# Layer-0 setup reordered and every slot of the issue tables rewritten in a two-layer graph network

## The chip, the cores and the metric

The kernel runs on one core of one Trainium2 chip. The metric is the device time of one execution in microseconds (us), as a median of three runs. The engines are TensorE (PE), VectorE (DVE), ScalarE (ACT), GpSimd (POOL) and SyncE (SP), which here only issues DMAs.

## The reference

Two graph blocks with residuals work on 128 graphs of 128 nodes with 128 features each, in float32.

```
h = relu(layernorm(x))
for l in 0..4:                                   # block 0: gated graph network, five layers
    m   = h @ weight[l];  agg = A^T @ m          # A = (adj != 0), one matrix for each graph
    r, z = sigmoid(...), sigmoid(...);  n = tanh(agg-part + r * (h @ w_hn + b_hn))
    h   = (1 - z) * n + z * h                    # GRU cell with w_ih, w_hh, b_ih, b_hh
x = x + h * nodemask
g = relu(layernorm(x))
s = (adj @ g + eps * g) @ W1 + b1                # block 1: 512 hidden features
x = x + silu(rmsnorm(s) * rms_weight) @ W2 + b2
```

## The kernel before, in words

Four graphs make a group (128 partitions x 512 columns); there are 32 groups. Each float32 operand of a product is held as two float16 parts, high and low, so that a product of 128x128 by 128x512 takes three matmuls. `state_hi` (ACT) and `state_lo` (POOL) make the two parts of a new state. Three groups are in block 0 at once, as streams s0, s1 and s2; one group is in block 1, which the code calls the tail. The products `weight[l] @ w_ih^T` are made once, at the start, as `w_agg[l]`.

**Order of the work.** Every engine has its own instruction order, written out by `schedule` (L281). A phase has 65 slots and handles the tail of one group; a layer has 39 slots; the streams are 26 slots apart, so that the same step of the next stream comes every 13 slots. Each named step has a slot in `AT_LAYER` or `AT_TAIL` (L46 to L82), and an engine issues its steps in the order of the slots. Slots are no times: only the order on one engine follows from them, and semaphores do the rest. Five units of 13 slots make a phase. I call the stretch from one `gate_z` on PE to the next one a unit.

**Steps of a layer.** PE: `hidden_r`, `agg` (8 matmuls of 128 columns, `aggregate`), `input_r`, `input_n`, `hidden_n`, `gate_z` (6 matmuls). ACT: `agg_hi`, `sigmoid_r` (L584), `tanh` (L593), `sigmoid_z` (L589), `state_hi` (L601). DVE: `agg_lo`, `reset` (L763), `add_input` (L770), `z_state` (L777), `mix` (L783), `new_state` (L789). POOL: `state_lo` (L466). SP: `flip_hi` and `flip_lo` (L368), which transpose the state by DMA for the next layer's `agg`. `gate_z` of a stream overwrites the bank that `reset` reads, so PE waits for `reset`.

**Steps of a tail.** `back` (PE, L1023) transposes the final state and needs `state_lo`; `x1`, `stats1`, `seen1` and `moments1` (DVE) and `spread1` (ACT, L560) start the second layer norm; `pow1` (POOL), `relu1`, `ln1_hi` (ACT), `ln1_lo` (POOL), `sums`, `gram`, `mean_sq`, `rows`, `chunk0` to `chunk3`, `project0` to `project3` (PE) with `norm`, `sigmoid`, `silu`, `hi` and `lo` of each chunk follow. `prepare` does the first layer norm of a later group: `node_hi0`, `node_lo0` (L743), the DMA transpose `flip_first` (L373) and on POOL the join `state0` (L459). The last layer's `state_lo` writes `final_parts`.

**Start.** `setup` of each engine runs ahead of the schedule: weights are transposed on PE, the first group's layer norm is done, `product(0)` is made. DVE's setup ends with the bias columns; then comes `stats0` of group 1. SP issues the large loads first to last, ACT's queue the five small columns (4-byte elements).

Of the kernel before, what the change touches and what calls it, by code (L numbers as in the profile page):

```python
# [10 lines left out]
P = 128  # L11
# [73 lines left out]
def gnn_pair_kernel(nc, x, adj, nodemask, gru_weight, w_ih, w_hh, b_ih, b_hh,  # L85
# [22 lines left out]
    with ctx:  # L108
# [223 lines left out]
        def at(q, step):  # L332
            return q == AT_TAIL[step]
# [7 lines left out]
        def _(sp):  # L341
# [13 lines left out]
            sp.dma_start(gru_in[:, :, :], gru_weight.rearrange("l d e -> d l e")).then_inc(gru_loaded, 16)  # L355
            load_adj(0, 0)
            load_xin(1, 0)
            load_adj(1, 0)
            load_xin(2, 0)
            load_adj(2, 0)  # L360
            sp.dma_start(w1_in[:, :], W1).then_inc(late_loaded, 16)
            sp.dma_start(mask_in[:, :], nodemask).then_inc(late_loaded, 16)
            sp.dma_start(w2_in[:, :, :], W2.rearrange("(c p) d -> p c d", p=P)).then_inc(rows_loaded, 16)
            sp.dma_start(rms_w_rows[:, :], rms_weight.partition_broadcast(P)).then_inc(rows_loaded, 16)
            sp.dma_start(b2_rows[:, :], b2.partition_broadcast(P)).then_inc(rows_loaded, 16)
# [48 lines left out]
            def begin(s, n, q):  # L414
                m = order(s, n)
                if at(q, "load_res0") and is_first(m, 0):
                    load_xres(0, 0)
# [112 lines left out]
        def _(act):  # L530
            act.preload_act_table_set("sigmoid_and_others")
            with nc.allow_non_contiguous_dma(reason="bias columns of a few hundred numbers, once"):
                act.dma_start(bih_in[:, :], b_ih.rearrange("(g p) -> p g", p=P)).then_inc(bias_loaded, 16)
                act.dma_start(bhh_in[:, :], b_hh.rearrange("(g p) -> p g", p=P)).then_inc(bias_loaded, 16)
                act.dma_start(b1_in[:, :], b1.rearrange("(c p) -> p c", p=P)).then_inc(columns_loaded, 16)
                act.dma_start(rms_w[:, :], rms_weight.rearrange("(c p) -> p c", p=P)).then_inc(columns_loaded, 16)
            act.dma_start(eps_col[:, :], epsilon.partition_broadcast(P)).then_inc(columns_loaded, 16)
# [6 lines left out]
            def setup():  # L544
                act.wait_ge(w_hh_turned, 1)
                act.activation(w_state[:, HI, :], b_g[1][:, 0:3 * P], ACT.Copy, scale=WEIGHT_SCALE)\
                    .then_inc(w_state_hi, 1)
                spread(0, 0)
                act.wait_ge(gru_turned, 1)
                act.activation(gruT[:, 0:4, :], b_a[1][:, :].rearrange("p (l d) -> p l d", l=4), ACT.Copy)\  # L550
                    .then_inc(gru_copied, 1)
# [3 lines left out]
                w_agg_high(0)  # L555

# [112 lines left out]
        def _(dve):  # L669
# [18 lines left out]
            def setup():  # L688
# [13 lines left out]
                take_edges(0, 0)  # L702

                dve.wait_ge(state0_hi, 1)
                dve.scalar_tensor_tensor(out=state0_parts[0][:, LO, :], in0=b_a[0][:, :], scalar=0.0,
                                         in1=state0_parts[0][:, HI, :], op0=ALU.max, op1=ALU.subtract)\
                    .then_inc(state0_parts_ready[0], 16)
                dve.tensor_scalar(state0[0][:, :], b_a[0][:, :], 0.0, None, ALU.max).then_inc(state0_ready[0], 1)
# [199 lines left out]
        def _(pe):  # L908
            def product(l):
                if l >= len(spots):  # L910
                    pe.wait_ge(w_agg_ready, l - len(spots) + 1)
                pe.matmul(spots[l % 2][:, 0:3 * P], gruT[:, l, :], w_ihT[:, :], start=True, stop=True)\
                    .then_inc(w_product, 1)

            def setup():
# [5 lines left out]
                pe.wait_ge(w_ih_loaded, 16)  # L921
                for g in range(3):
                    ins = pe.transpose(b_g[2][:, g * P:(g + 1) * P], w_ih_in[:, g, :], ident[:, :])
                ins.then_inc(w_ih_turned, 1)
                pe.wait_ge(gru_loaded, 16)
                for l in range(LAYERS):
                    spot = b_a[1][:, l * P:(l + 1) * P] if l < 4 else b_q[:, 0:P]
                    ins = pe.transpose(spot, gru_in[:, l, :], ident[:, :])
                ins.then_inc(gru_turned, 1)
# [4 lines left out]
                pe.wait_ge(w_ih_copied, 1)  # L934
                pe.wait_ge(gru_copied, 2)
                product(0)
# [211 lines left out]
```

## Time and profile before

| | us |
|---|---|
| median of three runs (1079.97 to 1082.92) | 1080.25 |
| the profiled execution, its own time | 1078.08 |
| its span in the trace | 1076.2 |
| PE busy | 1013.0 (94%) |
| DVE busy | 950.0 (88%) |
| ACT busy | 796.3 (74%) |
| POOL busy | 794.6 (74%) |

The busy times overlap, as the engines run side by side. Matmuls are pipelined, so that a matmul's shown length is longer than its distance to the next one; the distance between starts is what counts. The granted TensorE clock is in full over nearly all of the span and falls in its last 50 us.

### The profile page before, as it was taken

Reading aid. Unit: us, or ns where it says so; the run is one execution under the profiler, and the core shown is the slowest. Engines: PE = TensorE matmul, PEld = TensorE weight load, DVE = VectorE, ACT = ScalarE, POOL = GpSimd, SP = SyncE. Lnnn points to the kernel's source line nnn. Section 1 sums busy time; section 2 is a strip of 40 time slices with the busy share of each in tenths; the row PEclk is TensorE's granted clock in tenths of the full one; section 3 lists DMA queues with packets and bytes.
Section 4 is the critical chain, followed back from the end, with each engine's and each line's share of the span. In section 5 each row is a group of like instructions: output and inputs, shape, how many; then the busy total and the mean of one; then the engine's idle time right before and its main releaser. Section 6 shows DMA issues by size and latency. Waiting matters only on the chain.

```text
span 1076.2 us, 21784 instructions
## 1 busy us (share of the span) xinstructions
PE 1013.0 (94%) x7254; PEld 568.1 (53%) x7254; DVE 950.0 (88%) x2072; ACT 796.3 (74%) x1484; POOL 794.6 (74%) x712
## 2 busy tenths in 40 slices
PE   5898999999999999999999999999999999998856
PEld 2454555555555555555555555555555555554433
DVE  5889999999999999999999999999999999977732
ACT  3667778777877878778778777787787787876632
POOL 2344787778878777888788787888877888777654
PEclk9999999999999999999999999999999999999965
DMA  5443344235334424433433443343244333322200
GB/s 149 88 90 79 69 82 96 60 89 104 83 78 88 88 58 97 97 78 84 101 70 74 91 94 82 88 93 85 66 92 98 73 78 88 69 52 55 53 10 20
DMA packets 277976, 85.81 MB, mean 80 GB/s; under 512 B 209968, under 2 KB 277680, under 8 KB 277936
## 3 DMA queue, kind: packets, MB, share of 16 engines
q1 hardware_dynamic: 275936, 85.31, 35.6%
q8 instruction: 20, 0.33, 0.1%
q10 hardware_dynamic: 2000, 0.01, 0.1%
q14 instruction: 20, 0.16, 0.1%
HBM read 26.81 MB, written 8.39 MB: 33 GB/s over the span
## 4 chain that ended last, share of the span: by engine, by line
PE 64%; DVE 8%; ACT 7%; POOL 7%; DMA 6%; issue 6%; SPq 2%; POOLq 0%; ACTq 0%; DVEq 0%
PE b_g L942 34%; PE b_a L942 6%; PE b_p L1082 6%; PE b_q L942 5%; PE b_a L953 5%; DMA first_state_parts<-first_node_parts 3%; PE b_q L1052 2%; DMA node_parts<-state_parts 2%; ACT b_g L589 2%; SPq L368 2%; PE b_q L1035 2%; POOL state_parts L466 2%; POOL final_parts L466 1%; PE b_q L1023 1%; POOL adj_parts L523 1%
## 5 line engine op out<-in xcount | busy, mean ns | idle before, releaser
L942 PE MATMUL b_g<-state_parts,w_state 128*128 128x512 f16 x1152 | 313.6, 380 | 6.6 <-DVE reset_hn L763 6.4
L942 PE MATMUL b_g<-agg_parts,w_agg 128*128 128x512 f16 x960 | 249.3, 380 | 7.4 <-ACT agg_parts L579 7.1
L466 POOL TENSOR_TENSOR state_parts<-state,state_parts 128x512 f16<-128x512 f32 x128 | 148.4, 1159 | 62.3 <-ACT state_parts L601 62.2
L601 ACT ACTIVATE state_parts<-state 128x512 f16<-128x512 f32 x128 | 80.3, 628 | 148.0 <-DVE state L789 148.0
L492 POOL TENSOR_TENSOR active<-normed,sigm 128x512 f32<-128x512 f32 x128 | 163.0, 1274 | 18.1 <-ACT sigm L629 13.4
L942 PEld LDWEIGHTS b_g<-state_parts,w_state 128*128 128x128 f16 x1152 | 104.3, 98 | 119.9 <-DVE reset_hn L763 21.1
L496 POOL TENSOR_TENSOR active_parts<-active,active_parts 128x512 f16<-128x512 f32 x128 | 148.3, 1159 | 0.8 <-ACT active_parts L633 0.8
L942 PEld LDWEIGHTS b_g<-agg_parts,w_agg 128*128 128x128 f16 x960 | 91.2, 98 | 108.6 <-issue 5.5
L593 ACT ACTIVATE ncand<-npre,bih_in 128x512 f32<-128x512 f32 x160 | 114.8, 718 | 26.0 <-DVE npre L770 23.7
L942 PE MATMUL b_a<-agg_parts,w_agg 128*128 128x512 f16 x480 | 130.4, 381 | 0.0
L763 DVE SCALAR_TENSOR_TENSOR reset_hn<-b_g,hn_bias,rgate 128x512 f32<-128x512 f32 x160 | 119.5, 747 | 5.7 <-PE b_g L942 4.6
L839 DVE SCALAR_TENSOR_TENSOR normed<-b_q,b_scaled,rms_rows 128x512 f32<-128x512 f32 x128 | 95.5, 746 | 26.7 <-PE b_q L942 20.6
L942 PE MATMUL b_q<-sum_parts,w 128*128 128x512 f16 x384 | 109.5, 396 | 9.1 <-DVE normed L839 8.4
L584 ACT ACTIVATE rgate<-b_g,gate_bias 128x512 f32<-128x512 f32 x160 | 110.0, 687 | 6.6 <-PE b_g L942 3.2
L770 DVE TENSOR_TENSOR npre<-b_a,reset_hn 128x512 f32<-128x512 f32 x160 | 109.7, 685 | 4.5
L757 DVE TENSOR_TENSOR agg_parts<-b_a,agg_parts 128x512 f16<-128x512 f32 x160 | 109.0, 681 | 4.1 <-ACT agg_parts L579 4.0
L777 DVE TENSOR_TENSOR b_a<-b_g,state 128x512 f32<-128x512 f32 x128 | 89.2, 697 | 26.4 <-ACT b_g L589 25.3
L589 ACT ACTIVATE b_g<-b_g,gate_bias 128x512 f32<-128x512 f32 x160 | 104.9, 656 | 9.5 <-PE b_g L942 5.2
L789 DVE SCALAR_TENSOR_TENSOR state<-nmix,b_a 128x512 f32<-128x512 f32 x160 | 109.3, 683 | 2.5
L1082 PE MATMUL b_p<-w,active_parts 128*128 128x128 f16 x1536 | 104.5, 222 | 6.2 <-POOL active_parts L496 6.2
L783 DVE SCALAR_TENSOR_TENSOR nmix<-b_g,ncand 128x512 f32<-128x512 f32 x160 | 109.0, 681 | 0.0
L1082 PEld LDWEIGHTS b_p<-w,active_parts 128*128 128x128 f16 x1536 | 94.6, 99 | 23.3 <-POOL active_parts L496 7.4
(117 smaller groups left out, 1741.5 us busy)
## 6 DMA issues: line engine op xcount, KB each, us to landing
xin<-in_x_dram SPq DMA_DIRECT2D x32, 256.0 KB, 3.1
adj_in<-in_adj_dram SPq DMA_DIRECT2D x32, 256.0 KB, 2.9
xres<-in_x_dram SPq DMA_DIRECT2D x32, 256.0 KB, 3.0
out_dram<-xout SPq DMA_DIRECT2D x32, 256.0 KB, 2.6
node_parts<-state_parts SPq DMA_TRANSPOSE x256, 2.4
w_in<-in_L_gnn_W_dram SPq DMA_DIRECT2D x2, 256.0 KB, 4.5
adjT_parts<-adj_parts SPq DMA_TRANSPOSE x32, 3.1
first_state_parts<-first_node_parts SPq DMA_TRANSPOSE x31, 3.1
```

Of the source, the lines that this page charges most:

```text
L466: pool.tensor_tensor(new[:, LO, :], state[s][:, :], new[:, HI, :], ALU.subtract).then_inc(h_lo[s], 1)
L492: pool.tensor_tensor(active[c][:, :], normed[c][:, :], sigm[c][:, :], ALU.mult)\
L496: pool.tensor_tensor(active_parts[c][:, LO, :], active[c][:, :], active_parts[c][:, HI, :], ALU.subtract).then_inc(active_lo, 1)
L584: act.activation(rgate[s][:, :], b_g[s][:, :], ACT.Sigmoid, bias=gate_bias[:, RST:RST + 1], scale=1.0 / GATE_SCALE).then_inc(r_ready[s], 1)
L589: act.activation(zgate[s][:, :], b_g[s][:, :], ACT.Sigmoid, bias=gate_bias[:, UPD:UPD + 1], scale=1.0 / GATE_SCALE).then_inc(z_ready[s], 1)
L593: act.activation(ncand[s][:, :], npre[s][:, :], ACT.Tanh, bias=bih_in[:, NEW:NEW + 1], scale=1.0 / GATE_SCALE).then_inc(n_ready[s], 1)
L757: dve.tensor_tensor(agg_parts[s][:, LO, :], b_a[s][:, :], agg_parts[s][:, HI, :], ALU.subtract)\
L763: dve.scalar_tensor_tensor(out=reset_hn[s][:, :], in0=b_g[s][:, :], scalar=hn_bias[:, 0:1], in1=rgate[s][:, :], op0=ALU.add, op1=ALU.mult)\
L770: dve.tensor_tensor(npre[s][:, :], b_a[s][:, :], reset_hn[s][:, :], ALU.add)\
L789: dve.scalar_tensor_tensor(out=state[s][:, :], in0=nmix[s][:, :], scalar=-STATE_SCALE, in1=zstate[s][:, :], op0=ALU.mult, op1=ALU.add)\
L942: ins = pe.matmul(out[:, :], w[:, wp, g * P:(g + 1) * P], parts[:, ap, :], start=(first and k == 0), stop=(last and k == len(which) - 1))
L1082: ins = pe.matmul(b_p[:, g * P:(g + 1) * P], active_parts[c][:, part, g * P:(g + 1) * P], w2[:, wp, c, :], start=(c == 0 and part == HI an ...
```

## The change

It has two parts. All slots of both tables are new. And the start is reordered: five small column loads move from ACT's queue to SP's; `gru_in` is loaded in two pieces; the loads of `W1`, the mask, `W2` and the row vectors go behind the columns; the first `spread`, the first `product` and the first group's relu and split stand ahead of the transposes of the other four layer weights; the relu'd state is written by ACT rather than by DVE. `STEP`, `LAG` and `HASTE` stay.

```diff
 AT_LAYER = dict(
-    hidden_r_hi=7, hidden_r_lo=9, agg_of_hi=12, agg_of_lo=12, input_r=17, input_n=20, hidden_n=21, gate_z=29,
-    agg_hi=9, sigmoid_r=14, sigmoid_z=24, tanh=23, state_hi=34,
-    agg_lo=12, reset=22, add_input=23, z_state=29, mix=30, new_state=31, edges=13,
-    state_lo=38,
-    flip_hi=18, flip_lo=25,
+    hidden_r_hi=3, hidden_r_lo=3, agg_of_hi=7, agg_of_lo=9, input_r=15, input_n=19, hidden_n=19, gate_z=25,
+    agg_hi=8, sigmoid_r=15, sigmoid_z=26, tanh=25, state_hi=33,
+    agg_lo=5, reset=16, add_input=17, z_state=26, mix=26, new_state=27, edges=32,
+    state_lo=30,
+    flip_hi=16, flip_lo=19,
 )
 AT_TAIL = dict(
-    back=5, sums=29, gram=33, mean_sq=38, rows=44, chunk0=43, chunk1=52, chunk2=55, chunk3=67,
-    project0=68, project1=77, project2=78, project3=87,
-    spread1=9, spread0=24, relu1=20, sums_hi=25, copy_rows=42, sigmoid0=48, sigmoid1=49, sigmoid2=53, sigmoid3=65,
-    hi0=51, hi1=61, hi2=71, hi3=74, node_hi0=40,
-    x1=4, stats1=7, seen1=8, moments1=9, sums_lo=29, gram_prod=30,
-    mean_sq_read=38, norm0=47, norm1=50, norm2=52, norm3=62, out=89, stats0=12, seen0=20, moments0=23,
-    norm0_in=38, node_lo0=43,
-    silu0=55, silu1=56, silu2=63, silu3=67, x1_b2=34, pow1=13, pow_ms=40, pow0=37, lo0=57,
-    lo1=67, lo2=73, lo3=84, state0=61,
-    load_adj=13, load_res=0, load_x=47, store=125, flip_first=38,
-    add_eps=28, adj_hi=41, adj_lo=42, flip_adj=54, ln1_hi=20, ln1_lo=19,
+    back=3, sums=27, gram=33, mean_sq=40, rows=44, chunk0=42, chunk1=49, chunk2=55, chunk3=61,
+    project0=71, project1=74, project2=79, project3=86,
+    spread1=9, spread0=25, relu1=16, sums_hi=26, copy_rows=43, sigmoid0=47, sigmoid1=54, sigmoid2=60, sigmoid3=69,
+    hi0=55, hi1=66, hi2=70, hi3=74, node_hi0=42,
+    x1=0, stats1=3, seen1=3, moments1=4, sums_lo=26, gram_prod=29,
+    mean_sq_read=32, norm0=40, norm1=46, norm2=53, norm3=58, out=82, stats0=6, seen0=16, moments0=17,
+    norm0_in=31, node_lo0=39,
+    silu0=47, silu1=47, silu2=61, silu3=65, x1_b2=30, pow1=5, pow_ms=36, pow0=26, lo0=49,
+    lo1=63, lo2=66, lo3=73, state0=46,
+    load_adj=1, load_res=10, load_x=37, store=81, flip_first=22,
+    add_eps=27, adj_hi=42, adj_lo=46, flip_adj=48, ln1_hi=19, ln1_lo=15,
...
 )
...
-            sp.dma_start(gru_in[:, :, :], gru_weight.rearrange("l d e -> d l e")).then_inc(gru_loaded, 16)
+            sp.dma_start(gru_in[:, 0, :], gru_weight[0]).then_inc(w_ih_loaded, 16)
             load_adj(0, 0)
             load_xin(1, 0)
+            sp.dma_start(bih_in[:, :], b_ih.rearrange("(g p) -> p g", p=P)).then_inc(bias_loaded, 16)
+            sp.dma_start(bhh_in[:, :], b_hh.rearrange("(g p) -> p g", p=P)).then_inc(bias_loaded, 16)
+            sp.dma_start(gru_in[:, 1:, :], gru_weight[1:].rearrange("l d e -> d l e")).then_inc(gru_loaded, 16)
             load_adj(1, 0)
             load_xin(2, 0)
             load_adj(2, 0)
+            sp.dma_start(b1_in[:, :], b1.rearrange("(c p) -> p c", p=P)).then_inc(columns_loaded, 16)
+            sp.dma_start(rms_w[:, :], rms_weight.rearrange("(c p) -> p c", p=P)).then_inc(columns_loaded, 16)
+            sp.dma_start(eps_col[:, :], epsilon.partition_broadcast(P)).then_inc(columns_loaded, 16)
+            # W1, mask, W2 and the row vectors: now load_late(), called at load_res0 (slot 0)
...
             def setup():                                    # ACT
+                spread(0, 0)
                 act.wait_ge(w_hh_turned, 1)
                 act.activation(w_state[:, HI, :], b_g[1][:, 0:3 * P], ACT.Copy, scale=WEIGHT_SCALE)\
                     .then_inc(w_state_hi, 1)
-                spread(0, 0)
-                act.wait_ge(gru_turned, 1)
-                act.activation(gruT[:, 0:4, :], b_a[1][:, :]...).then_inc(gru_copied, 1)
+                act.wait_ge(w_ih_turned, 1)
+                act.activation(gruT[:, 0, :], b_q[:, 0:P], ACT.Copy).then_inc(gru_copied, 1)
                 node_hi0(0, 0)
                 act.wait_ge(x_turned, 1)
-                act.activation(state0_parts[0][:, HI, :], b_a[0][:, :], ACT.Relu).then_inc(state0_hi, 1)
+                act.activation(state0[0][:, :], b_a[0][:, :], ACT.Relu).then_inc(state0_ready[0], 1)
+                act.wait_ge(state0_ready[0], 1)
+                act.activation(state0_parts[0][:, HI, :], state0[0][:, :], ACT.Copy).then_inc(state0_hi, 1)
                 w_agg_high(0)
+                act.wait_ge(gru_turned, 1)
+                act.activation(gruT[:, 1:, :], b_a[1][:, :]...).then_inc(gru_copied, 1)
...
                 normalize0(0, 0)                            # DVE
-                dve.wait_ge(gru_turned, 1)
-                dve.tensor_copy(gruT[:, 4, :], b_q[:, 0:P]).then_inc(gru_copied, 1)
-                node_lo0(0, 0)
                 take_edges(0, 0)
+                node_lo0(0, 0)
                 dve.wait_ge(state0_hi, 1)
-                dve.scalar_tensor_tensor(out=state0_parts[0][:, LO, :], in0=b_a[0][:, :], ...)
-                dve.tensor_scalar(state0[0][:, :], b_a[0][:, :], 0.0, None, ALU.max).then_inc(state0_ready[0], 1)
+                dve.tensor_tensor(state0_parts[0][:, LO, :], state0[0][:, :], state0_parts[0][:, HI, :], ALU.subtract)
...
-                pe.wait_ge(w_ih_loaded, 16)                 # PE
+                pe.wait_ge(w_ih_loaded, 16 * 2)
...
+                product(0)                                  # now ahead of the transposes of x and of layers 1 to 4
```

## Rows read from the trace of the kernel before

**Rows 1.** Page, part 1: busy us, share of the span, xinstructions, by engine.

```profile
PE 1013.0 (94%) x7254; PEld 568.1 (53%) x7254; DVE 950.0 (88%) x2072; ACT 796.3 (74%) x1484; POOL 794.6 (74%) x712
```

**Rows 2.** Windows: window, length, busy us by engine, PEclk, DMA share, GB/s.

```profile
500.00:600.00 100.00, 99.31 (x749) 56.87 (x748) 95.14 (x214) 79.69 (x152) 79.36 (x72) 1.00 0.40 89
```

**Rows 3.** Waits, 300 to 900 us: engine, line, releaser; total us, times, longest.

```profile
PEld b_g L942 <- DVE reset_hn L763: 11.3, 40, 0.3
```

**Rows 4.** PE timeline, two `back` of stream s0: start, length, instruction, [idle before].

```profile
375.23 0.61 PE L1023 MATMUL b_q<-ident,final_parts 128*128 128x128 f16 x8 [0.55 <-POOL final_parts L466]
...
467.75 0.61 PE L1023 MATMUL b_q<-ident,final_parts 128*128 128x128 f16 x8 [0.55 <-POOL final_parts L466]
```

**Rows 5.** DVE timeline: one unit from `reset` to `reset`; one phase later.

```profile
501.62 0.75 DVE L763 SCALAR_TENSOR_TENSOR reset_hn<-b_g,hn_bias,rgate 128x512 f32<-128x512 f32 x1
502.29 0.37 DVE L730 BATCH_NORM_AGGREGATE ln_mean_var<-ln_stats 128x2 f32<-128x6 f32 x4
502.57 0.66 DVE L770 TENSOR_TENSOR npre<-b_a,reset_hn 128x512 f32<-128x512 f32 x1
...
504.63 0.70 DVE L777 TENSOR_TENSOR b_a<-b_g,first_state 128x512 f32<-128x512 f32 x1
...
506.56 0.75 DVE L763 SCALAR_TENSOR_TENSOR reset_hn<-b_g,hn_bias,rgate 128x512 f32<-128x512 f32 x1
...
532.09 0.75 DVE L763 SCALAR_TENSOR_TENSOR reset_hn<-b_g,hn_bias,rgate 128x512 f32<-128x512 f32 x1
```

**Rows 6.** Timeline of PE over the same unit.

```profile
501.05 1.50 PE L1082 MATMUL b_p<-w,active_parts 128*128 128x128 f16 x24
502.43 0.82 PE L942 MATMUL b_g<-first_state_parts,w_state 128*128 128x512 f16 x3
503.09 1.46 PE L942 MATMUL b_g<-agg_parts,w_agg 128*128 128x512 f16 x6
...
507.44 0.81 PE L942 MATMUL b_g<-state_parts,w_state 128*128 128x512 f16 x3
```

**Rows 7.** Timeline of ACT over the same unit: `spread1` and `sigmoid_z`.

```profile
502.69 0.20 ACT L560 ACTIVATE ln_var<-ln_mean_var 128x4 f32<-128x4 f32 x1 [0.22 <-DVE ln_mean_var L730]
...
503.94 0.66 ACT L589 ACTIVATE b_g<-b_g,gate_bias 128x512 f32<-128x512 f32 x1
```

**Rows 8.** DVE, SP and POOL timeline: `node_lo0`, `flip_first`, `state0` of one group.

```profile
517.68 0.68 DVE L743 SCALAR_TENSOR_TENSOR first_node_parts<-ln_out,first_node_parts 128x512 f16<-128x512 f32 x1
...
522.26 1.25 SPq L373 DMA_TRANSPOSE first_state_parts<-first_node_parts  x1
...
525.42 1.16 POOL L459 TENSOR_TENSOR first_state<-first_state_parts 128x512 f32<-128x512 f16 x1 [0.63 <-DMA first_state_parts<-first_node_parts]
```

**Rows 9.** Start timeline: `stats0`, `node_hi0` of group 1; `input_r`, `sigmoid_r` of group 0.

```profile
14.17 0.86 DVE L724 BATCH_NORM_STATS2 ln_stats<-xin 128x6 f32<-128x128 f32 x4
...
18.03 0.63 ACT L572 ACTIVATE first_node_parts<-ln_out 128x512 f16<-128x512 f32 x1 [2.35 <-DVE ln_out L738]
...
19.29 1.44 PE L942 MATMUL b_g<-agg_parts,w_agg 128*128 128x512 f16 x3 [3.54 <-ACT agg_parts L579]
...
20.83 0.69 ACT L584 ACTIVATE rgate<-b_g,gate_bias 128x512 f32<-128x512 f32 x1 [1.68 <-PE b_g L942]
```

**Rows 10.** Timeline of SP at the start: its last load and the first transpose.

```profile
11.44 0.43 SPq L365 DMA_DIRECT2D b_rows<-in_L_gnn_b_dram  x1
19.41 1.34 SPq L373 DMA_TRANSPOSE first_state_parts<-first_node_parts  x1
```

**Rows 11.** DMA issues, 0 to 60 us: queue, count, KB each, landing us.

```profile
adj_in<-in_adj_dram SPq DMA_DIRECT2D x4, 256.0 KB, 6.4
...
eps_col<-in_L_gnn_epsilon_dram ACTq DMA_DIRECT2D x1, 0.5 KB, 6.6
```

**Rows 12.** PE timeline near the end: `project0`, then the last `back`.

```profile
1041.00 1.48 PE L1082 MATMUL b_p<-w,active_parts 128*128 128x128 f16 x12
1042.28 0.88 PE L1023 MATMUL b_q<-ident,final_parts 128*128 128x128 f16 x8
```

More of the change, by code:

```diff
@@ new lines @@
+    norm0_in=31, node_lo0=39,
[3 more added lines that the diff above has]
+    add_eps=27, adj_hi=42, adj_lo=46, flip_adj=48, ln1_hi=19, ln1_lo=15,
+    product1=10, product2=11, product3=39, product4=40, turn_w1=35, make_gram=49,
+    w_agg_hi1=20, w_agg_hi2=28, w_agg_hi3=43, w_agg_hi4=48, w1T_copy=42, w1_hi=3, w2_hi=17,
+    w_agg_lo1=20, w_agg_lo2=29, w_agg_lo3=46, w_agg_lo4=61, edges1=7, edges2=8, columns=4,
@@ L82 @@
+    mask_turn=31, gram_parts=57, w1_lo=48, w2_lo=64,
+    w1_rms=59, load_res0=0, load_x0=1,
 )
@@ L354, in _ @@
             sp.dma_start(w_ih_in[:, :, :], w_ih.rearrange("(g p) e -> p g e", p=P)).then_inc(w_ih_loaded, 16)
-            sp.dma_start(gru_in[:, :, :], gru_weight.rearrange("l d e -> d l e")).then_inc(gru_loaded, 16)
+            sp.dma_start(gru_in[:, 0, :], gru_weight[0]).then_inc(w_ih_loaded, 16)
             load_adj(0, 0)
             load_xin(1, 0)
+            with nc.allow_non_contiguous_dma(reason="bias columns of a few hundred numbers, once"):
+                sp.dma_start(bih_in[:, :], b_ih.rearrange("(g p) -> p g", p=P)).then_inc(bias_loaded, 16)
+                sp.dma_start(bhh_in[:, :], b_hh.rearrange("(g p) -> p g", p=P)).then_inc(bias_loaded, 16)
+            sp.dma_start(gru_in[:, 1:, :], gru_weight[1:].rearrange("l d e -> d l e")).then_inc(gru_loaded, 16)
             load_adj(1, 0)
@@ L360, in _, with load_late @@
             load_adj(2, 0)
[L361 to L365, printed above, removed]
+            with nc.allow_non_contiguous_dma(reason="bias columns of a few hundred numbers, once"):
+                sp.dma_start(b1_in[:, :], b1.rearrange("(c p) -> p c", p=P)).then_inc(columns_loaded, 16)
+                sp.dma_start(rms_w[:, :], rms_weight.rearrange("(c p) -> p c", p=P)).then_inc(columns_loaded, 16)
+            sp.dma_start(eps_col[:, :], epsilon.partition_broadcast(P)).then_inc(columns_loaded, 16)
+            def load_late():
+                sp.dma_start(w1_in[:, :], W1).then_inc(late_loaded, 16)
+                sp.dma_start(mask_in[:, :], nodemask).then_inc(late_loaded, 16)
+                sp.dma_start(w2_in[:, :, :], W2.rearrange("(c p) d -> p c d", p=P)).then_inc(rows_loaded, 16)
+                sp.dma_start(rms_w_rows[:, :], rms_weight.partition_broadcast(P)).then_inc(rows_loaded, 16)
+                sp.dma_start(b2_rows[:, :], b2.partition_broadcast(P)).then_inc(rows_loaded, 16)
             def flip(s, part, done):
@@ L531, in _ @@
             act.preload_act_table_set("sigmoid_and_others")
[L532 to L537, printed above, removed]
             def w_agg_high(l):
@@ L698, in setup @@
                 normalize0(0, 0)
[L699 to L700 removed]
+                take_edges(0, 0)
                 node_lo0(0, 0)
[L702 removed]
                 dve.wait_ge(state0_hi, 1)
[L705 to L706 removed]
+                dve.tensor_tensor(state0_parts[0][:, LO, :], state0[0][:, :], state0_parts[0][:, HI, :], ALU.subtract)\
                     .then_inc(state0_parts_ready[0], 16)
[L708 removed]
                 w_agg_low(0)
@@ L920, in setup @@
                 ins.then_inc(w_hh_turned, 1)
-                pe.wait_ge(w_ih_loaded, 16)
+                pe.wait_ge(w_ih_loaded, 16 * 2)
                 for g in range(3):
[L923 to L929, printed above, removed]
+                    pe.transpose(b_g[2][:, g * P:(g + 1) * P], w_ih_in[:, g, :], ident[:, :])
+                pe.transpose(b_q[:, 0:P], gru_in[:, 0, :], ident[:, :]).then_inc(w_ih_turned, 1)
+                pe.wait_ge(w_ih_copied, 1)
+                pe.wait_ge(gru_copied, 1)
+                product(0)
                 for g in range(GRAPHS):
@@ L933, in setup @@
                 ins.then_inc(x_turned, 1)
-                pe.wait_ge(w_ih_copied, 1)
-                pe.wait_ge(gru_copied, 2)
-                product(0)
+                pe.wait_ge(gru_loaded, 16)
+                for l in range(1, LAYERS):
+                    ins = pe.transpose(b_a[1][:, (l - 1) * P:l * P], gru_in[:, l, :], ident[:, :])
+                ins.then_inc(gru_turned, 1)
                 pe.wait_ge(w_state_ready, 1)
```

12 lines of the change are left out of this document (5 added, 7 removed).

## The prediction

> **What bounds the kernel now.** I read part 1 of the page first: PE is busy for 94% of the span [rows 1]. The windows show more: in the middle PE is busy for 99.31 of 100 us at the full clock (2.4 GHz), with DVE at 95.14, ACT at 79.69 and POOL at 79.36 [rows 2]. Lengths of matmuls overlap, so I go by starts. Three matmuls of 512 columns take 503.09 - 502.43 = 0.66 us, 0.22 each; 24 of 128 columns take 502.43 - 501.05 = 1.38, 0.057 each [rows 6]. A phase has 105 of the one and 108 of the other: 22.7 + 6.1, with `mean_sq` and the row transposes 30.1 us. One phase takes 532.09 - 501.62 = 30.47 [rows 5]. So only 0.4 us of a phase isn't plain matmul issue.
>
> Second, there is the loop through DVE. `reset` at 501.62 lasts 0.75 us, and `gate_z` starts at 502.43, 0.06 us after it; the next `reset` ends at 507.31, the next `gate_z` starts at 507.44 [rows 5, 6]. The waits agree: 40 weight loads waited for `reset`, 11.3 us in all [rows 3]. So PE and the loop `gate_z`, `sigmoid_z`, `z_state`, `mix`, `new_state`, `reset` are both at their limit, and a table that lengthens either stretch of it costs at once.
>
> Third, `back` of stream s0 waited 0.55 us for POOL's low part, in the same way 92.52 us later, three phases on [rows 4]. Three plain phases are 91.41, so this wait costs 1.11 us in three phases, or 0.37 in each: PE's 0.55, and what DVE loses behind it.
>
> **The change, part by part.** All sums are against the profiled execution: 1078.08 us, with a span of 1076.2; it lies 2.2 under the median 1080.25. I apply the same difference to the median.
>
> *Order within a layer.* Taken modulo 13, both tables give PE the same ring: `input_r`, `hidden_r`, `input_n`, `hidden_n`, `agg`, `gate_z`. Only the low part of `hidden_r` comes ahead of `input_n` now. This moves 0.22 us of cover from the wait for `reset` to that for `sigmoid_r`. DVE, ACT and POOL keep their rings. I take 0; bounds: a gain of 0.1 and a loss of 0.22 in a unit, where nothing of a tail stands between `hidden_n` and `gate_z`. In the new table 0.45 us of `agg` and at least 0.65 of a tail do in every unit, 1.1 us; `reset` needs 0.75 + 0.06 and the pipeline's end, so it is just enough.
>
> *`stats1` behind `reset`.* This is the step that costs. Before, `stats1` (0.86 us, the same operation as in [rows 9]) stood ahead of `reset`. Now DVE issues `reset`, `stats1`, `add_input`, `moments1`, and ACT still has `spread1` ahead of `tanh` and `sigmoid_z`. From `reset` to the next `z_state`: 0.67 (501.62 to 502.29), 0.90 for `stats1` with its own wait, 0.6 for `add_input` (its 0.66 less the overlap with the next), 0.37 for `moments1`, 0.3 for the two parts of `spread1` (0.20 each, overlapped), 0.65 for `tanh` (taken as long as `sigmoid_z`, 0.66), 0.69 from `sigmoid_z` to `z_state` (503.94 to 504.63) [rows 5, 7, 9]: 4.2. From `z_state` to `reset` is 506.56 - 504.63 = 1.93. So the unit takes 6.1, against 506.56 - 501.62 = 4.94 before. The unit ahead of it loses `stats1` and one of `project1` and `project2` (12 matmuls, 0.68); it is then bound by PE: 18 x 0.22 + 16 x 0.057 for `agg` and `back` + 24 x 0.057 for two projections = 6.2. Before it was one phase less the other four units, some 6.9. Both units: 12.3 against 11.84, a loss; with PE's pitch at 0.216 it is 12.2. I take +0.36 a phase; bounds 0 (if `z_state` has slack that I don't see) and +0.7.
>
> *`gram_prod`, `norm2`, `mean_sq`, chunks.* `gram_prod` goes behind `reset`, under `gate_z`; `norm2` comes in its place ahead of a `reset`; `mean_sq` moves 0.84 us of PE over to the next unit. By the same sum the three other units stay at 18.6. I take 0, bounds -0.3 and +0.3 a phase.
>
> *`state_lo`, `state0` and the wait of `back`.* POOL's `state_lo` now stands ahead of `silu2`. Before, the join and a silu stood ahead of it, 1.1 to 1.3 us each. `flip_first` was issued 522.26 - 518.36 = 3.9 us after `node_lo0` had ended, as SP had the flips of another unit ahead of it; the join began 3.16 us after that issue [rows 8]. In the new table the transpose goes out at once, the join lands about 4 us earlier, and the low part for `back` is finished some 0.2 us ahead of PE. I take the whole wait as gone: -0.37 a phase; bounds 0 and -0.37.
>
> Sum of a phase: +0.36 - 0.37 + 0 = about 0. With 28 full phases (32 groups less filling and emptying) -0.3 us; bounds 28 x -0.67 = -19 and 28 x +1.0 = +28, ends that would need every term to fall the same way. In between I go by the ends of single terms: about -10 and +10.
>
> *Start.* Before, `stats0` of group 1 began at 14.17, `node_hi0` at 18.03, and only behind it came `agg_hi`, `input_r` at 19.29 and `sigmoid_r` at 20.83 [rows 9]. Now `agg_hi` stands ahead of `node_hi0`, so `input_r` is through before it, and `sigmoid_r` follows `node_hi0` directly: 18.66 instead of 20.83, -2.2. DVE's setup loses two copies of about 0.6 and 0.3 us, but its weight copy now waits for one transpose more: -0.6. Together -2.8 at stream s0, and the filling of the pipeline is a chain, so I carry it through in full. Bounds: -3.5, and +1.5 if the columns come late. SP has 8 issues more ahead of the first transpose, some 0.5 us each: from 11.87 to about 16, ahead of 19.41 [rows 10]; so the cover is 3 us, and beyond it each us counts. The wait that the change adds is that of DVE for the columns, now at slot 4 with `agg_lo` of stream s0 queued behind it. On ACT's queue the last column took 6.6 us to land, beside large loads that took 6.4 [rows 11]; issued at about 10 they land at about 16 to 17. DVE, which comes to them at about 15 (13.6 for the end of its setup, then 0.86 of `stats0` and 0.4 of `moments0`), then stands still for 1 to 2 us, most of it time in which it would have waited for POOL's `pow0` anyway.
>
> A rule of the Trainium skill speaks against this move: in "DMA: Bandwidth & Descriptors", section "Queues, rings and completion order", each DMA engine takes turns between the queue rows that have work, so columns on ACT's row pass beside the loads of SP's, and on SP's row they queue behind them. The trace doesn't decide, as 6.6 and 6.4 us are alike. By the rule the columns land behind all the large loads; this is the third rival below.
>
> *End.* `project0` of group 30 took 1.28 us ahead of the last `back` (1041.00 to 1042.28, at the low clock) [rows 12]. Now `back` stands ahead of it and waits only for `norm3`: -0.6. The last tail keeps its order on every engine. The earlier emptying phases have `stats1` behind `reset` as above, and the wait of `back` gone: 0, bounds +-2.
>
> Sum: -0.3 - 2.8 - 0.6 = -3.7 us. Profiled execution 1074.4; median **1076.5**.
>
> **Rivals.** (1) *Only the wait of `back` goes.* `stats1` costs nothing, as the unit ahead gives all of it back. For it: the total of DVE's work is unchanged. Against: the sum of lengths above runs through ACT, which can't start `tanh` before `moments1`. Then 28 x -0.37 = -10.4, with start and end -13.8: 1066.5. (2) *POOL waits for the transpose ahead of `silu0`, and it gets slower.* Before, two silus and a low part filled POOL's time until the join; now the join (`state0`, slot 46) and `adj_lo` stand ahead of `silu0` (47). If the transpose lands later than about 0.5 us after the point where `silu0` could start, `hi0` on ACT holds up `state_hi`, `agg_hi`, `tanh` and `sigmoid_z` behind it, and `reset` a unit later. For it: the join already waits 0.63 us now, with more work ahead of it [rows 8]. Against: POOL is idle for 20% [rows 2]. Each phase then takes 0.35 us more: +9.8 - 3.4 = +6.4: 1086.7. (3) *The start gives nothing*: the columns or the later loads hold up DVE for 2.8 us, or what is gained is waited for at the first full phase: 1076.5 + 2.8 = 1079.3.
>
> **How the numbers follow.** Forecast 0.42, rivals 0.22, 0.22 and 0.14. The forecast's own range is 1072 to 1081. 0.3% is 3.2 us, about what a measurement can tell from no change. Of the forecast's 0.42, 0.26 lies below 1077, 0.14 within and 0.02 above; rival 1 is all faster, rival 2 all slower, rival 3 0.02, 0.10 and 0.02. Faster 0.50, same 0.24, slower 0.26. The range reaches to both outer rivals: 1065 to 1088.
>
> **What would show it.** Right: one phase of 30.8 us in all three streams, without the wait of `back`; in the unit of `stats1` 6.1 us from `reset` to `reset`, with `tanh` starting right behind `spread1`; `sigmoid_r` of group 0 at 18 to 18.6 us. Wrong: phases of 30.5 (rival 1); phases over 31.1, with ACT idle ahead of `hi0` for POOL's `silu0` (rival 2); DVE idle at the columns beyond 16 us (rival 3). A `gate_z` that waits for `reset` in every unit would break the first step.

## The result and the profile after

The changed kernel takes 1088.08 us, median of 5 runs (1086.31 to 1089.46), against 1080.25 (1079.85 to 1083.31) for the kernel before on the same chip. The ratio is 1.0062, with a 95% interval from 1.0043 to 1.0082: slower, by 7.8 us of the medians (6.75 of the means, from which the ratio is made). The prediction said 1076.5 and "faster". The profiled execution took 1088.08 us, with a span of 1086.3, 10.0 more than before.

Page, part 1, and the window 500 to 600 us of the changed kernel; they answer to [rows 1, 2]:

```profile
PE 1016.6 (94%) x7254; PEld 566.5 (52%) x7254; DVE 974.2 (90%) x2070; ACT 796.8 (73%) x1486; POOL 780.8 (72%) x712
...
500.00:600.00 100.00, 97.92 (x743) 55.79 (x741) 96.47 (x213) 77.79 (x148) 78.63 (x72) 1.00 0.38 84
```

PE, which had 0.7 us idle in 100, now has 2.1, at the same full clock. DVE has two instructions fewer and yet 24.2 us more of busy time. The groups of lines tell which instructions these are: the two of the changed kernel, then the same two of the kernel before.

```profile
L754 DVE TENSOR_SCALAR edges<-adj_in 128x512 f16<-128x512 f32 x32 | 32.2, 1010 | 0.0
L742 DVE TENSOR_SCALAR ln_out<-xin,ln_mean_var,ln_rstd 128x128 f32<-128x128 f32 x128 | 41.6, 384 | 0.0
```

```profile
L738 DVE TENSOR_SCALAR ln_out<-xin,ln_mean_var,ln_rstd 128x128 f32<-128x128 f32 x128 | 35.5, 342 | 1.7 <-POOL ln_rstd L446 1.7
L750 DVE TENSOR_SCALAR edges<-adj_in 128x512 f16<-128x512 f32 x32 | 17.0, 532 | 0.0
```

`edges`, the same instruction on the same shapes, went from a mean of 532 ns to 1010, and the `norm0_in` copies from 342 to 384. Together 15.2 + 6.1 = 21.3 of the 24.2 us. No other operation of VectorE does this: behind 100 us, the longest instance of every other group lies within 0.04 us of its shortest, while `edges` goes from 0.42 to 1.45 us and a single `norm0_in` copy from 0.33 to 0.75. So an instruction's own duration had changed, and the next view to open was that of its neighbours.

The start came out near the forecast. ACT of the changed kernel (it answers to [rows 9], where `sigmoid_r` of group 0 stood at 20.83), and DVE at the columns:

```profile
18.66 0.67 ACT L593 ACTIVATE rgate<-b_g,gate_bias 128x512 f32<-128x512 f32 x1
```

```profile
14.68 0.38 DVE L734 BATCH_NORM_AGGREGATE ln_mean_var<-ln_stats 128x2 f32<-128x6 f32 x4
14.97 0.26 DVE L880 TENSOR_SCALAR eps_ident<-ident,eps_col 128x128 f32<-128x128 f32 x1
```

DVE reads the columns at 14.97 without a wait: they were issued on SP's queue at 8.72 to 9.82 us and had landed by 12.90, 3.1 to 3.5 us after their issue, where I had taken 6.6 us and a landing at 16 to 17. The first `reset` starts at 20.32 us instead of 22.96 (-2.64). Fifteen units on, the changed kernel leads by 108.96 - 104.98 = 3.98 us. Then it loses. The times from `reset` to `reset`, taken from DVE's timeline and written as three phases of five units each (us):

```
                 phase a                    phase b                    phase c                   sum
before           6.25 5.63 6.92 4.94 6.73   6.25 5.64 6.92 5.02 6.73   6.59 5.63 7.62 4.94 6.73   92.53
after            7.48 6.48 5.90 5.99 5.78   7.34 5.63 6.04 5.99 5.78   7.34 5.63 7.01 5.99 5.80   94.18
join behind      7.47 5.70 5.96 5.99 5.77   7.35 5.63 6.03 5.99 5.77   7.34 5.63 6.08 5.99 5.80   92.50
and x1_b2 ahead  7.14 5.69 5.97 5.98 5.77   7.16 5.64 6.03 5.98 5.77   7.17 5.63 6.08 5.98 5.80   91.78
```

(The last two rows are experiments told below.) Three phases cost 1.60 to 1.68 us more in each of the last seven of nine such rounds; in the first two it was -0.09 and +0.47. At the end of the last full round the lead of 3.98 has become a lag of 953.41 - 945.53 = 7.88; while the pipeline empties, 2.1 more are lost, where I had a gain of 0.6. -4.0 + 11.9 + 2.1 = +10.0, the whole difference of the spans.

Two units of the changed kernel stand out: 6.48 where the other two phases have 5.63, and 7.01 where they have 5.90 and 6.04. DVE and POOL around the second:

```profile
465.90 1.44 DVE L754 TENSOR_SCALAR edges<-adj_in 128x512 f16<-128x512 f32 x1
467.27 0.74 DVE L843 SCALAR_TENSOR_TENSOR normed<-b_q,b_scaled,rms_rows 128x512 f32<-128x512 f32 x1
...
471.41 0.86 DVE L728 BATCH_NORM_STATS2 ln_stats<-x 128x6 f32<-128x128 f32 x4
```

```profile
465.90 1.16 POOL L477 TENSOR_TENSOR final_parts<-state,final_parts 128x512 f16<-128x512 f32 x1
467.02 1.46 POOL L503 TENSOR_TENSOR active<-normed,sigm 128x512 f32<-128x512 f32 x1
```

and PE, whose `back` answers to [rows 4]:

```profile
468.06 0.62 PE L1028 MATMUL b_q<-ident,final_parts 128*128 128x128 f16 x8 [0.78 <-DVE normed L843]
```

`edges` has no dependency that would make it long: its idle time before is nil, and it lasts 1.44 us, until 0.28 us after POOL's `state_lo` has ended. POOL's next operation, which starts 0.32 us before `edges` ends, lasts 1.46 instead of 1.28. Behind `edges` stands `norm3`, and `back` waits for that: the wait of `back` for POOL (0.55 us) has become one for DVE (0.78 us). In the other unit it is POOL's join, and `norm1` is what PE waits for (0.47 us at 494.05):

```profile
492.00 1.33 DVE L754 TENSOR_SCALAR edges<-adj_in 128x512 f16<-128x512 f32 x1
```

```profile
491.90 1.15 POOL L470 TENSOR_TENSOR first_state<-first_state_parts 128x512 f32<-128x512 f16 x1 [0.75 <-DMA first_state_parts<-first_node_parts]
```

The third of three phases has `edges` at 479.63, 0.58 us long: POOL's operation beside it ended 0.31 us after it began. One line fits `edges` throughout: its length is the larger of 0.42 us and the time to the end of the POOL operation that was running when it started, plus 0.28. In the traces of the kernel before, the changed one and ten of the experiments (all but run 1, whose form differs) there are 331 of them behind 100 us, and 288 lie within 0.04 us of it. Of the 43 others, 7 started within 0.02 us of POOL's operation, where the records don't say who came first; the other 36 stood beside `pow_ms`, a POOL operation on 4 columns, which did not hold `edges` up but was itself held up. The kernel before has this pair in one phase of three:

```profile
639.58 0.42 DVE L750 TENSOR_SCALAR edges<-adj_in 128x512 f16<-128x512 f32 x1
```

```profile
638.72 1.32 POOL L486 TENSOR_TENSOR rms<-mean_sq,minus_half 128x4 f32<-128x4 f32 x1 [0.35 <-DVE mean_sq L831]
```

In its two other phases slot 13 put `edges` where POOL's operation was about to end (0.42) or had 0.42 us left (0.70).

### The profile page after: what moved, and what is told of

Its sections match the earlier page's. It is cut to its first block and busy times, and to the rows that moved or that the text cites. A ratio compares the mean times of both kernels' runs of the same rounds, so it can differ in the third digit from the quotient of the medians.

```text
span 1086.3 us, 21793 instructions
## 1 busy us (share of the span) xinstructions
PE 1016.6 (94%) x7254; PEld 566.5 (52%) x7254; DVE 974.2 (90%) x2070; ACT 796.8 (73%) x1486; POOL 780.8 (72%) x712
## 5 line engine op out<-in xcount | busy, mean ns | idle before, releaser
L947 PEld LDWEIGHTS b_g<-state_parts,w_state 128*128 128x128 f16 x1152 | 100.6, 98 | 139.1 <-DVE reset_hn L767 23.4
L588 ACT ACTIVATE agg_parts<-b_a 128x512 f16<-128x512 f32 x160 | 93.7, 586 | 29.5 <-PE b_a L958 29.4
L1087 PE MATMUL b_p<-w,active_parts 128*128 128x128 f16 x1536 | 110.0, 224 | 5.4 <-POOL active_parts L507 5.4
L1087 PEld LDWEIGHTS b_p<-w,active_parts 128*128 128x128 f16 x1536 | 97.1, 100 | 20.8 <-POOL active_parts L507 6.5
```

The source lines that it names most:

```text
L947: ins = pe.matmul(out[:, :], w[:, wp, g * P:(g + 1) * P], parts[:, ap, :], start=(first and k == 0), stop=(last and k == len(which) - 1))
L1087: ins = pe.matmul(b_p[:, g * P:(g + 1) * P], active_parts[c][:, part, g * P:(g + 1) * P], w2[:, wp, c, :], start=(c == 0 and part == HI an ...
```

## The experiments

Two theories stood against each other at first. **A**: `edges` and `norm0_in` are held up by POOL, and DVE hands this on. **B**, my second rival: the join `state0` ahead of `silu0` makes ACT wait ahead of `hi0`. This wait is there:

```profile
ACT active_parts L642 <- POOL active L503: 37.1, 31, 1.7
```

37.1 us in 31 waits, where the kernel before had 2.7 us in 4. Each ratio below is to the kernel before, timed on the same chip beside the run; there it took 1079.1 to 1080.2 us, so that medians of different runs may be compared to about 1 us.

**1. `edges` with two inputs, in the same place.**

```
-dve.tensor_scalar(edges[s], adj_in[s], 0.0, None, ALU.not_equal)
+dve.scalar_tensor_tensor(out=edges[s], in0=adj_in[s], scalar=0.0, in1=adj_in[s],
+                         op0=ALU.not_equal, op1=ALU.mult)
```

> The changed kernel with `edges` written as a two-input operation on VectorE, (adj != 0) * adj, in the same place (the same values, since adj holds only 0 and 1). Theory A (the loop is longer because the one-input form, which took 0.42 us alone, took 1.33 to 1.45 us beside a GpSimd operation): the two-input form is not stretched, takes about 0.68 us everywhere, three phases take about 92.9 us instead of 94.16, the kernel about 1077 us. Theory B (the loop is longer because GpSimd's join `state0` stands ahead of `silu0` and ScalarE's `hi0` waits about 1.0 us for it): nothing that this edit touches, 1087 to 1089 us, or if the one-input form was only long because VectorE had slack there, the same.

Measured: 1094.7 us, ratio 1.0133 (1.0118 to 1.0148), three phases 95.0. Neither theory's number. The shortest `edges` is 681 ns, the longest 1716:

```profile
589.59 1.62 DVE L754 SCALAR_TENSOR_TENSOR edges<-adj_in 128x512 f16<-128x512 f32 x1
```

```profile
589.51 1.15 POOL L470 TENSOR_TENSOR first_state<-first_state_parts 128x512 f32<-128x512 f16 x1 [0.77 <-DMA first_state_parts<-first_node_parts]
590.62 1.60 POOL L534 TENSOR_TENSOR adj_parts<-adj_eps,adj_parts 128x512 f16<-128x512 f32 x1
```

The join ends at 590.66, `edges` at 591.21, 0.55 us later. So the form is held up in the same way, and my idea that only the one-input form is was wrong. The run tells more than it was made for. The three units with `edges` grew to 6.76, 7.30 and 6.06, by 0.28, 0.29 and 0.26 us: what `edges` takes longer (0.68 - 0.42), the loop takes longer. It stands on the chain in all three phases.

**2. `edges` back at its old slot.**

```
-... new_state=27, edges=32,
+... new_state=27, edges=13,
```

> The changed kernel with `edges` alone moved back to the slot it had before (13 instead of 32), the form unchanged. Theory A: it no longer starts beside `state_lo` and the join, its mean goes from 1.01 us back to 0.45 to 0.65, three phases 92.6 to 93.2 us, the kernel 1074 to 1079 us. Theory B: 1087 to 1089 us, with ScalarE's wait of 1.0 us ahead of `hi0` unchanged.

Measured: 1087.46, ratio 1.0067 (1.0054 to 1.008), three phases 94.15: a miss for A's number. `edges` got shorter, but not to what it was in the old table: 0.41, 0.79 and 1.19 us in three phases. With every other slot changed, the old place is beside other operations of POOL (`state_lo` ended 0.50 us after its start, `add_eps` 0.91 us after). The unit with the 1.19 went from 5.79 to 6.83. So this run doesn't part A from B; it shows that a slot is a good place only beside a given order of the other engine.

**3. The join behind `silu0`, `silu1` and `lo0`.**

```
-    lo1=63, lo2=66, lo3=73, state0=46,
+    lo1=63, lo2=66, lo3=73, state0=50,
```

> The changed kernel with GpSimd's join `state0` alone moved from 46 to 50, behind `silu0`, `silu1` and `lo0`. Theory B: ScalarE's wait ahead of `hi0` shrinks from 1.0 us to below 0.3, 0.35 us a phase or more come back, the kernel about 1078 us. Theory A: the `edges` that took 1.33 us beside the join now stands beside `adj_lo` or `silu0` and stays long; 1086 to 1089 us.

Measured: 1075.21, ratio 0.995 (0.9937 to 0.9963). One number, and 12.9 us of the changed kernel are back: by the totals, theory B. The units say otherwise (the table above). Phase b has the same units as in the changed kernel, 30.77 against 30.78, although the wait ahead of `hi0` (0.96 to 1.38 us in each phase of the changed kernel) has gone from all three phases, but for 0.08 us in one. The time came back in the two units with a long `edges`, 6.48 to 5.70 and 7.01 to 6.08. The move changed what stands beside `edges`:

```profile
579.91 0.55 DVE L754 TENSOR_SCALAR edges<-adj_in 128x512 f16<-128x512 f32 x1
```

```profile
579.01 1.16 POOL L534 TENSOR_TENSOR adj_parts<-adj_eps,adj_parts 128x512 f16<-128x512 f32 x1
580.13 1.46 POOL L503 TENSOR_TENSOR active<-normed,sigm 128x512 f32<-128x512 f32 x1
```

The POOL operation beside `edges`, which had begun 0.11 us ahead of it, now begins 0.90 us ahead. The other long `edges`, beside `state_lo`, is at 0.42 us: with the join ahead of it, `state_lo` now starts 0.08 us behind `edges` and is itself the longer one (1.35 instead of 1.16).

```profile
554.56 0.42 DVE L754 TENSOR_SCALAR edges<-adj_in 128x512 f16<-128x512 f32 x1
```

```profile
554.64 1.35 POOL L477 TENSOR_TENSOR final_parts<-state,final_parts 128x512 f16<-128x512 f32 x1
```

A's expectation ("stays long") had overlooked this shift.

**4. The start alone**: new loads and setup, late loads at slot 0, all other slots as before (`load_res0=0`, the rest of both tables is that of the kernel before).

> The kernel before with the new loads, the new setup and the late loads at slot 0, but all other slots of the two tables as before. If the start is worth what the changed kernel's trace shows (first `new_state` 2.64 us earlier) and the loop costs nothing: 1077 to 1078 us, phases of 30.8 us as before. Rival (what the start gains is waited for again behind it): 1080 us, with the resets of round 3 where they were before.

Measured: 1077.84, ratio 0.9976 (0.9966 to 0.9987), three phases 92.56. By the medians of 11 and 17 executions the start is worth 2.4 us. The two traced executions don't show it: the first `reset` of run 4 comes 1.4 us earlier (21.57), its first full round takes 1.2 us more, and the spans are 1076.5 and 1076.2. So the 2.4 us rest on the times alone. The steady phases are those of the kernel before: what they lose in the changed kernel comes from the tables.

**5. `edges` two slots later, the join left in front.** Here A and B say different things of one wait. From here on the expectations write A' for theory A without its limit to the one-input form, which run 1 had refuted.

```
-... edges=32,
+... edges=34,
```

> The changed kernel with `edges` alone at slot 34 instead of 32, which puts two of its three places behind one more two-input read from PSUM (`norm1`, `norm3`, 0.68 us), and GpSimd's join left ahead of `silu0`. Theory A' (an operation of VectorE that reads only SBUF stands still until the GpSimd operation that was running at its start has ended, and the loop is longer by what `edges` stands): it starts 0.68 us later against `state_lo` and the join, stands 0.3 to 0.5 us less long, 0.58 to 0.80 us instead of 1.33 to 1.45, three phases 92.6 to 93.4 us, the kernel 1075 to 1083 us, with ScalarE's wait of about 1.0 us ahead of `hi0` still there. Theory B (the join ahead of `silu0` costs through that wait): 1087 to 1089 us.

Measured: 1077.43, ratio 0.9982 (0.9974 to 0.9991), three phases 92.93. ACT's wait ahead of `hi0` is still there:

```profile
ACT active_parts L642 <- POOL active L503: 40.8, 31, 1.5
```

and `edges`, which starts 0.78 us behind the join instead of 0.11, takes 0.67:

```profile
580.16 0.67 DVE L754 TENSOR_SCALAR edges<-adj_in 128x512 f16<-128x512 f32 x1
```

```profile
579.38 1.16 POOL L470 TENSOR_TENSOR first_state<-first_state_parts 128x512 f32<-128x512 f16 x1 [0.74 <-DMA first_state_parts<-first_node_parts]
```

10.7 us came back with the wait untouched. The edit also puts `norm1` and `norm3`, for which PE waits, ahead of `edges`, so how much of the 10.7 is the shorter `edges` and how much the order, this run doesn't part. In run 3 no instruction of DVE moved: only the length of `edges` and the wait ahead of `hi0` changed there, and phase b speaks against the wait. Theory A stands, and B's wait costs nothing that these runs can show.

**6. The join ahead of `silu0` in the old table** (run 4's kernel, `state0=61` to `54`).

> The kernel before with the new start, and with GpSimd's join `state0` alone moved from slot 61 to 54, so that it stands ahead of `silu0` as in the changed kernel, while `edges` keeps the places where it took 0.42 to 0.70 us. Theory B: ScalarE waits about 1 us ahead of `hi0` and the phases grow by 0.35 us or more: 1077.8 + 28 x 0.35 = 1088 us. Theory A': `edges` stays below 0.75 us, the phases stay at 30.85 us, 1077 to 1079 us.

Measured: 1199.73, ratio 1.1114 (1.11 to 1.1129), phases of 35.3 us: far beyond both numbers, with `edges` short (mean 543 ns). The waits name it:

```profile
POOL first_state L470 <- DMA first_state_parts<-first_node_parts: 107.7, 31, 6.0
ACT active_parts L642 <- POOL active L503: 103.4, 31, 5.2
```

So rival 2's mechanism exists: where the transpose lands late, the join holds POOL for 107.7 / 31 = 3.5 us each time, ACT for 3.3 us ahead of `hi0`, and a phase grows by 4.4. In the changed kernel ACT waits for 1.2 us on average, and this is hidden. Where between 1.2 and 3.3 us it begins to cost was not tried.

**7. `stats1` ahead of `reset`** (run 3's kernel).

```
-    x1=0, stats1=3, seen1=3, ... state0=50
+    x1=0, stats1=2, seen1=2, ... state0=50
```

> The kernel of the run with the join behind `silu0` (1075.2 us), and with the four `stats1` and their check (seen1) in slot 2 instead of 3, so ahead of `reset` of group 1 instead of behind it. If `stats1` behind `reset` costs 0.36 us a phase, as the prediction put it: 30.83 - 0.36 = 30.5 us a phase, the kernel about 1065 us. If `reset` is waited for (its product, then sigmoid_r, are what comes last): then moving 0.4 us of `stats1` ahead of it delays it and everything behind it, 31.0 us a phase, 1080 us. If there is slack on both sides: 1075 us.

Measured: 1089.2, ratio 1.0095 (1.008 to 1.0109), three phases 94.40. The unit of `stats1` falls from 5.99 to 5.66, by 0.33, as I had it (0.36); but the unit ahead rises from 5.96 to 6.87, by 0.91, the whole of `stats1` (0.86) and a little more, and in phase c by 1.07, as `reset` was what came next on the chain. In this table `stats1` behind `reset` is the cheaper place by 0.6 us a phase.

**8. `x1_b2` ahead of `pow0`** (run 3's kernel): does the stretch of `norm0_in` cost?

```
-... x1_b2=30, ... state0=50
+... x1_b2=18, ... state0=50
```

> The kernel of the run with the join behind `silu0` (1075.2 us), and with GpSimd's `x1_b2` at slot 18 instead of 30, so ahead of `pow0` and `add_eps` and no longer beside `norm0_in`. Theory A': the four `norm0_in` take 1.11 us instead of 1.28 to 1.44, the unit with `mean_sq_read` goes from 7.34 to 7.48 to about 7.05 to 7.17, 0.2 to 0.35 us a phase, the kernel 1065 to 1070 us, unless `state_lo` or `add_eps` now stands beside `norm0_in`, in which case 1075 us. If VectorE's stretch there is hidden by the wait for `mean_sq`: 1075 us.

Measured: 1067.79, ratio 0.9888 (0.9874 to 0.9903), three phases 91.78. `norm0_in` is alone now, 1.11 us for four in every phase:

```profile
567.81 1.11 DVE L742 TENSOR_SCALAR ln_out<-xin,ln_mean_var,ln_rstd 128x128 f32<-128x128 f32 x4
```

where the changed kernel has

```profile
485.16 1.44 DVE L742 TENSOR_SCALAR ln_out<-xin,ln_mean_var,ln_rstd 128x128 f32<-128x128 f32 x4
```

```profile
484.47 1.28 POOL L486 TENSOR_TENSOR x_b<-x,b_rows 128x512 f32<-128x512 f32 x1
```

The units fall from 7.47, 7.35, 7.34 to 7.14, 7.16, 7.17: by 0.33, 0.19 and 0.17, and the group itself from 1.44, 1.28, 1.28 to 1.11 by the same 0.33, 0.17, 0.17. One edit of POOL, one for one on DVE's chain.

**9. `state_lo` ahead of `silu2` in the old table** (run 4's kernel, `silu2=63` to `64`), the prediction's step on `back`.

> The kernel before with the new start (1077.84 us), and with GpSimd's `silu2` alone moved from slot 63 to 64, which puts it behind the `state_lo` that `back` waits for. The prediction's step on `back`: its wait of 0.55 us in one phase of three goes, and with it 0.37 us a phase, 1.11 in three phases: 92.55 - 1.11 = 91.4 us for three phases, the kernel about 1068 us. Theory A' beside it: with `state_lo` one operation earlier, `edges` of the next phase, which started 0.74 us behind it (0.70 us long), may meet `silu2` instead, which costs at most 0.6 us in three phases: 1073 us. Rival: `silu2`, and `hi1`, `lo1` behind it, become late by one `state_lo` (1.16 us) and cost what the wait gave: 1077 to 1079 us.

Measured: 1076.68, ratio 0.9967 (0.9956 to 0.9978), three phases still 92.57 in five rounds. `back` no longer waits (0.55 us before, [rows 4]), and nothing is gained, since the order now puts a `silu` beside an `edges` that had taken 0.42:

```profile
647.99 1.47 DVE L754 TENSOR_SCALAR edges<-adj_in 128x512 f16<-128x512 f32 x1
```

```profile
646.78 1.17 POOL L477 TENSOR_TENSOR final_parts<-state,final_parts 128x512 f16<-128x512 f32 x1
647.89 1.28 POOL L503 TENSOR_TENSOR active<-normed,sigm 128x512 f32<-128x512 f32 x1
```

In the last two full rounds the same `edges` started when `state_lo` had 0.20 and 0.07 us left, and took 0.48 and 0.42 us; these rounds are 92.02 and 91.92 us long. So the wait of `back` is worth about 0.6 us in three phases where `edges` doesn't take it back.

**10. Runs 3 and 8 with the join between `silu1` and `lo0`** (`state0=48, x1_b2=18`).

> The kernel of the best run (1067.8 us: join behind `lo0`, `x1_b2` ahead of `pow0`), with the join one place earlier, between `silu1` and `lo0` (slot 48 instead of 50). Theory A': `edges` keep their places against `adj_lo` and `silu0` (0.55 us), so the steady phases stay at 30.6 us, unless the one of slot 58 meets another operation; the emptying phases lose a unit of 12.6 us against 10.9 with the join ahead of `silu0`, so up to 1.7 us may come back: 1066 to 1068 us. Rival (any place of the join ahead of `lo0` lengthens the chain through `lo0`, `project0`): 1070 us or more.

Measured: 1066.42, ratio 0.9881 (0.9863 to 0.9899), the fastest of all, 13.6 us under the kernel before, timed beside it. The steady phases are those of run 8 (91.80); a unit of the emptying falls from 12.63 to 10.94, as expected. Between this run and run 8 the medians differ by 1.4 us with overlapping ranges, on different chips, so that the gain itself is not shown by the times.

**11. Only `x1_b2` moved in the changed kernel** (30 to 18, the join in front).

> The changed kernel (1088.08 us) with GpSimd's `x1_b2` alone moved from slot 30 to 18, the join left ahead of `silu0`. Theory A' says that the stretches of `norm0_in` and of `edges` are separate terms: `norm0_in` goes from 1.28 to 1.44 to 1.11 us and three phases lose the same 0.72 us as they did with the join behind `silu0`, 94.18 to 93.46, the kernel 1081 to 1082 us, with `edges` still at 1.33 to 1.45. Rival (what the join costs hides the other term): 1086 to 1089 us.

Measured: 1081.18, ratio 1.0016 (1.0007 to 1.0025), three phases 93.48, that is 0.70 less; `norm0_in` 1.11, `edges` still 1.32 and 1.44. The two stretches are separate terms and add up.

## Why the prediction was wrong

**The start** was near: `sigmoid_r` at 18.66, -2.6 at the first `reset` for my -2.8. Not all of it is the reordered start: in the nine traces with the new tables the first `reset` comes at 18.84 to 20.32 us, in the three with the new start and the old tables at 21.36 to 22.22. Rival 3's wait is out, as DVE did not stand still at the columns; and in the changed kernel the lead wasn't waited for at the first full round, which took 95.30 us against 95.39.

**The wait of `back`** for POOL went, as said (0.78 us for DVE's `norm3` took its place); but the step priced it as a gain of 0.37 a phase on its own. Run 9 takes it away alone and gains nothing in five rounds, as the same POOL order that brings `state_lo` forward decides what runs beside `edges`, and 0.2 a phase in the two rounds without that. The price was read wrongly: 92.52 - 91.41 compares with three times the phase from 501.62 to 532.09, and that phase holds none of the three `edges` (they stand at 547.07, 558.74 and 571.50). So part of the 1.11 us is the time of `edges` itself, such as 6.59 against 6.25 us in a unit two ahead of the one with `back`.

**`stats1` behind `reset`**: its unit takes 5.99 for the predicted 6.1, the one next to it 5.96 to 6.08 in run 3 for 6.2. The mechanism was right, the price too high: both together are 12.01 against 11.86 in the first phase of before, +0.15 for my +0.36. With the wait of `back` in them, both units of before are (6.92 + 4.94 + 6.92 + 5.02 + 7.62 + 4.94) / 3 = 12.12 us; so these two steps together, which I had at +0.36 - 0.37, are -0.11 in run 3.

**The step that failed** is the third, "by the same sum the three other units stay at 18.6. I take 0, bounds -0.3 and +0.3 a phase", with "DVE, ACT and POOL keep their rings" ahead of it. I checked the order of each engine against itself and took every duration as fixed. `edges`, whose slot moved from 13 to 32, wasn't in the list of what moves at all. The three other units, for which I had 18.6 us a phase, took 19.09 in the mean (19.74, 18.75 and 18.77 from the table): +0.5, where the bound was +0.3. Run 3 brings them to 18.82 and run 8 to 18.59. So the two stretches, 0.27 us of `edges` and 0.23 of `norm0_in`, are all that the step lacked; without them its sum holds. The rest of the stretch of `edges`, 7.01 - 6.08 = 0.93 us in one phase of three, fell into the unit ahead of `stats1`. It brought that pair of units to 12.31, which is near the 12.2 that I had; this is luck, as `stats1` was priced too high by 0.2 and `edges` filled the room. In all, the stretch of `edges` is 94.18 - 92.50 = 1.68 us in three phases, 0.56 in each, and 12.9 us by the two medians.

Run 3 took 1075.2 us where I had predicted 1076.5 for the changed kernel, and three phases of 92.50 against 92.53 before. That looks as if the sum had been right but for `edges`, and is so in part by chance: `norm0_in` still costs it 0.24 a phase, which the -0.11 of the pair and smaller gains cover, its trace leads by 3.8 us when the pipeline is full, and it loses 2.7 us while it empties, for my -2.8 and -0.6.

**The emptying**, +2.1 us for my -0.6, isn't explained in full. 0.6 of it lies before the last `reset` and 1.5 behind it. Of the 1.5, 0.86 is a `stats1` (at 1027.96) that stood ahead of that `reset` in the kernel before (at 1017.87). By their reset-to-reset units, 74.67 us in run 3 and 73.74 in run 10 against 73.88 in the changed kernel, it isn't the stretch; what the rest is stays open.

**Rival 2** came within 1.4 us of the result (1086.7) for a reason that isn't the one at work. Its wait exists, and moving the join takes the loss away. Only the units of phase b, and run 5, tell that the join acted on DVE through `edges`, not on ACT through `hi0`.

The Trainium skill states what I had not weighed, in "SBUF — State Buffer", section "Who interferes with whom": VectorE and GpSimd share one pair of ports to SBUF; an instruction of VectorE contends for it if it runs in a two-port mode (a `tensor_scalar` can), or if it has two inputs in SBUF while GpSimd's instruction reads SBUF; and in the two-port case whoever issues first has the pair for the whole instruction, while the other is blocked. The traces agree: 1.33 and 1.44 us for 0.42, and 1.62 for 0.68 with two inputs from SBUF. They also agree for what should not be held up: `stats1` with one input took 0.86 us at 471.41 across two POOL operations, as it did in [rows 9] at the start, and the 128x512 operations with one input in PSUM kept their 0.65 to 0.75. They disagree in the 36 cases beside `pow_ms`: GpSimd's operation was already running there, and `edges` was not blocked. There the measurement decides.

The evidence was in the trace of before. `edges` took 0.42 us twice and 0.70 once in three phases there, and its group's mean (532 ns) stands above its usual 422. An instruction with a fixed shape and two durations was the sign to look for.

## What to carry to other kernels

When slots move, list for each SBUF-only operation of VectorE what GpSimd runs at its new start; price it as the time to the end of that operation, in addition to what the dependencies say (the `pow` on 4 columns was an exception). An operation with one length for most of its instances and another for a few is where to look. When an edit gives back the time that a theory promised, still compare unit by unit: here the total spoke for the join's wait, and the unit where that wait was gone and nothing changed spoke against.

## What the runs showed of the hardware

- VectorE's `tensor_scalar` from SBUF to SBUF (128x512) takes 0.42 us alone, and ends 0.28 us after the GpSimd operation that was running when it started: 0.55 (0.26 left of it), 0.58 (0.30), 0.67 (0.38), 0.79 (0.51), 1.33 (1.04), 1.44 (1.16). With two SBUF inputs it ends 0.55 after it (all 27 instances of run 1 with one running), and takes 0.68 alone.
- It works in both directions: the GpSimd operation behind it took 1.46 instead of 1.28 us (`silu`), 1.60 instead of 1.16 (`adj_lo`, beside the two-input form).
- Where both have the same start in the records (465.90), GpSimd kept its 1.16 us and VectorE waited; in one such pair, in run 4, it was the reverse. A GpSimd `pow` on 4 columns that was already running did not hold `edges` up (36 times 0.42 us) and took 1.32 instead of 1.04 us itself. Why a short operand is different was not tried.
